# Scan stage of a two-layer state-space and expert kernel: two scans of 256 columns joined into one of 512, with a zero factor between the rows, and half of B's masked copies moved to ScalarE

## The chip, the core and the metric

The kernel runs on one core of a Trainium2 chip. Its time is the device time of one execution in microseconds (us), the median of the runs taken. TensorE has two clock levels, 1.2 and 2.4 GHz; the profile gives the granted clock of a stretch as a share of the upper one.

## The reference, cut to what matters

The program is two layers, each a token mixer and a mixture of experts, on 8 sequences (blocks) of 256 tokens with 128 features. The change touches the mixer of the first layer, a selective state-space model with 256 channels and 16 states per channel:

```python
pp = jnp.einsum('bld,ed->ble', X_main, W_ll) + b_ll
delta = jax.nn.softplus(pp[..., :D])
Bm = pp[..., D:D + N]
Cm = pp[..., D + N:]
A = -jnp.exp(A_log)
dA = jnp.einsum('bld,dn->bldn', delta, A)
A_bar = jnp.exp(dA)
zoh = (A_bar - 1.0) / dA
B_bar = zoh * (delta[..., None] * Bm[:, :, None, :])
U = X_main[..., None] * B_bar

def step(H, inp):
    Ab_t, U_t, C_t = inp
    H = Ab_t * H + U_t
    y_t = jnp.einsum('bn,bdn->bd', C_t, H)
    return (H, y_t)
_, Ys = lax.scan(step, H0, (A_bar.swapaxes(0, 1), U.swapaxes(0, 1), Cm.swapaxes(0, 1)))
X_gate = jax.nn.silu(jnp.einsum('bld,ed->ble', Xn, W_up2))
Y = Y_ssm * X_gate
```

`delta` cancels in `U`, since `zoh` times `delta` is (A_bar - 1) / A. The kernel therefore scans a shifted state, H plus x B / A, whose recurrence is "add a difference, multiply by the decay", and takes the shift off again at the end.

## The kernel before

Each engine has a program of its own, and semaphores order them; there is no scheduler, so an engine does its instructions in the order in which the code has them. The stage in question is called `main` on every engine. It goes through the 8 blocks b = 0 to 7, and in each through 16 steps s: a step has one half h = s % 2 of the channels (128 partitions) and one pair of states n = 2 (s // 2) and the next, called its two rows. Blocks alternate between two buffers (`par`); VectorE's and TensorE's loops over blocks 1 to 6 hold an odd and an even block.

A step passes through the engines like this:
- ScalarE makes the decays `abar` of the two rows, two exponentials of 256 columns (L1519), up to 8 steps ahead (it waits on `ab_free`).
- TensorE makes the differences x(t) B(t) - x(t-1) B(t-1) of both rows in one PSUM bank (`dw_bank`, three in turn), by two products (L1058, L1060) of the transposed block `xT` with `bd`, a table of identity-minus-shift matrices scaled by B. With fp32 operands a product shows as two passes in the profile. It waits on `ab_free` for the bank's last scan; in blocks with par 0 the first two steps wait for one scan more (`7 if s < 2 and par == 0 else 6`).
- VectorE scans the two rows one after the other (L508), each from the state 0.0, into `zb`. Then it multiplies the rows of the step before by C / A (`mult`, L471: two instructions where n2 = s // 2 is even, one where it is odd, in which case GpSimd multiplies the other).
- GpSimd adds the two rows (L1799), and TensorE sums them over the steps with the identity as weights (`y_sum`, L1028), six steps behind the scans.

Around this, within the steps of a block: TensorE transposes and projects the next block (`pro1` after step 1, `pro2`, L1006, after step 4; `pro2` waits until ScalarE has copied pro1's result, the last of these copies being L1472 in ScalarE's step 5), ScalarE scales rows of C that TensorE has broadcast (L1502), and GpSimd makes the next block's `bd` (L1778, 16 instructions of 258 columns a block). After the step 4 of a block VectorE finishes the block before (`finish`): x times `mcur` (L480), TensorE's sum in bank 5 minus that (L483, which waits for `p_free`, that is for the last `y_sum` of the old block, in TensorE's step 5), and the gate (L485). TensorE's first `y_sum` of the new block, in step 6, waits for L483 (`y_free`).

Ahead of the stage VectorE finishes `delta` (L460, eight instructions), and ScalarE starts the exponentials then.

## Time and profile before

| | us |
|---|---|
| median of 3 runs | 731.54 (727.35 to 732.69) |
| profiled execution, its own time | 730.27 |
| its span, from the first to the last instruction | 728.4 |
| granted TensorE clock, mean over the span | 0.899 |
| busy: TensorE / VectorE / GpSimd / ScalarE | 560.6 / 511.2 / 440.6 / 332.0 |
| all scans of L508 (256) | 161.1 |

The scan stage fills the span from about 118 to 379 us. A row of the order of time gives the start, the time from the first start to the last end, the engine, the line, what is written from what, the number of instructions that the row joins, and in brackets the idle time of the engine before it with what ended it, if it is above a fifth of a microsecond. A row of a group gives the number of instructions, the time they fill, the mean duration of one in ns, and the idle time of the engine in front of them.

### The profile page before, as it was taken

To read this page: it belongs to the slowest core of one execution; us is meant where nothing else is said; L and a number is where in the kernel's file an instruction comes from. 1 tells how busy PE (TensorE), PEld (TensorE's weight loads), DVE (VectorE), ACT (ScalarE), POOL (GpSimd) and SP (SyncE) were. 2 spreads that over 40 slices of the span, in tenths; PEclk is the share of its full clock that TensorE was granted. 3 is DMA by queue.
4 is the path that set the end of the run, shared out by engine and by line. 5 is a ranking of instruction groups with operands and counts; after the bars stand their busy time and mean duration, and the time that the engine had idled before them with its cause. 6 is when DMAs were issued, how large, how long until landed. Compare 5 with 4: busy or idle time off the path is not lost.

```text
span 728.4 us, 12967 instructions
## 1 busy us (share of the span) xinstructions
PE 560.6 (77%) x3447; PEld 412.7 (57%) x3448; DVE 511.2 (70%) x1215; ACT 332.0 (46%) x805; POOL 440.6 (60%) x541
## 2 busy tenths in 40 slices
PE   3598947998999899897858887507651798999991
PEld 3433425766766677675735565405410677999990
DVE  7666599999999899999966242466610467666664
ACT  2733595746666565575304242117500553444440
POOL 3200178999999999999786767841377001445551
PEclk9999988999999999999879999857755798999995
DMA  7998000000000000003004253779011010222115
GB/s 233 185 308 251 5 0 1 1 1 1 1 0 0 0 1 0 0 0 115 1 23 133 75 170 103 214 242 353 19 48 51 2 31 5 61 59 58 51 33 173
DMA packets 55016, 54.81 MB, mean 75 GB/s; under 512 B 7743, under 2 KB 44182, under 8 KB 53952
## 3 DMA queue, kind: packets, MB, share of 16 engines
q1 hardware_dynamic: 49584, 42.57, 19.7%
q0 software_dynamic: 5392, 11.76, 6.1%
q8 instruction: 18, 0.29, 0.2%
q14 instruction: 22, 0.18, 0.1%
HBM read 34.24 MB, written 21.12 MB: 76 GB/s over the span
## 4 chain that ended last, share of the span: by engine, by line
PE 40%; DVE 20%; POOL 14%; issue 8%; ACT 7%; another core or an unknown queue 6%; DMA 2%; DVEq 1%; SPq 0%; ACTq 0%; POOLq 0%
DVE arena L508 7%; PE bank L1369 6%; PE bank L1356 6%; POOL expert_rows L1840 5%; PE bank L1058 5%; PE bank L1060 4%; POOL bd L1787 4%; PE bank L1028 4%; DVE arena L471 2%; PE bank L963 2%; PE bank L998 2%; POOL arena L1799 2%; DVE bn L310 1%; PE bank L1213 1%
## 5 line engine op out<-in xcount | busy, mean ns | idle before, releaser
L508 DVE TENSOR_TENSOR_SCAN arena<-bank,arena 128x256 f32<-128x256 f32 x256 | 161.1, 668 | 5.3 <-issue 5.3
L1519 ACT ACTIVATE arena<-delta,nega 128x256 f32<-128x256 f32 (+1 forms) x256 | 107.6, 499 | 7.6 <-DVE delta L460 5.7
L1883 POOL DMA_INDIRECT pair_rows<-w1b,xnT x48 | 50.2, 1047 | 99.8 <-DVE w1b L773 83.9
L1799 POOL TENSOR_TENSOR arena<-arena 128x256 f32<-128x256 f32 x128 | 98.2, 771 | 19.1 <-DVE arena L471 14.0
L1058 PE MATMUL bank<-bd,xnw 128*128 128x258 f32 x256 | 84.6, 413 | 14.5 <-DVE arena L508 12.1
L1028 PE MATMUL bank<-arena,ident 128*128 128x256 f32 x256 | 79.2, 393 | 9.4 <-POOL arena L1799 5.7
L471 DVE SCALAR_TENSOR_TENSOR arena<-arena,inva,bank 128x256 f32<-128x256 f32 x192 | 82.7, 457 | 0.0
L1778 POOL TENSOR_TENSOR bd<-cfs,btok 128x258 f32<-128x258 f32 x128 | 79.3, 640 | 0.0
L1060 PE MATMUL bank<-bd,xnw 128*128 128x256 f32 x256 | 78.0, 387 | 0.0
L1058 PEld LDWEIGHTS bank<-bd,xnw 128*128 128x128 f32 x256 | 44.4, 193 | 37.9 <-DVE arena L508 19.5
L1502 ACT ACTIVATE hbuf<-bank,inva 128x256 f32<-128x256 f32 x64 | 26.8, 470 | 75.6 <-PE bank L1046 75.5
L1369 PE MATMUL bank<-arena,hbuf 128*128 x384 | 54.7, 285 | 0.8 <-issue 0.3
L1028 PEld LDWEIGHTS bank<-arena,ident 128*128 128x128 f32 x256 | 44.0, 195 | 18.0 <-POOL arena L1799 9.2
L1060 PEld LDWEIGHTS bank<-bd,xnw 128*128 128x128 f32 x256 | 49.8, 195 | 7.6
L1356 PE MATMUL bank<-xsT,xm 128*128 128x128 f32 x384 | 51.1, 276 | 0.6 <-DVE b1s L756 0.5
L1796 POOL TENSOR_TENSOR arena<-arena,hbuf 128x256 f32<-128x256 f32 x64 | 49.3, 770 | 0.9 <-DVE arena L471 0.8
L1840 POOL DMA_INDIRECT expert_rows<-gate,zbuf x32 | 41.2, 1288 | 12.8 <-issue 9.5
L1369 PEld LDWEIGHTS bank<-arena,hbuf 128*128 128x128 f32 x384 | 46.5, 191 | 3.6 <-issue 2.0
L1356 PEld LDWEIGHTS bank<-xsT,xm 128*128 128x128 f32 x384 | 46.6, 192 | 1.3 <-DVE b1s L756 0.8
L755 DVE COPY xm<-bd 128x512 f32 x48 | 20.5, 427 | 30.8 <-issue 29.6
L1751 POOL COPY hbuf<-xm 128x512 f32<-128x512 f32 (+1 forms) x8 | 4.8, 610 | 59.0 <-ACT gate L1446 59.0
L1787 POOL DMA_INDIRECT bd<-token_rows,zbuf x24 | 30.6, 1275 | 11.4 <-issue 7.0
(284 smaller groups left out, 1101.5 us busy)
## 6 DMA issues: line engine op xcount, KB each, us to landing
expert_rows<-bd SPq DMA_DIRECT2D x8, 1024.0 KB, 9.9
xnT<-expert_rows SPq DMA_DIRECT2D x4, 1024.0 KB
bd<-in_w SPq DMA_DIRECT2D x4, 1024.0 KB, 12.9
arena<-in_w SPq DMA_DIRECT2D x4, 1024.0 KB, 13.9
slots_in<-bd POOLq DMA_DIRECT2D x1, 3120.0 KB
xnT<-slots_in SPq DMA_DIRECT2D x48, 65.0 KB
xnw<-expert_rows SPq DMA_DIRECT2D x3, 1024.0 KB
bd<-in_w SPq DMA_DIRECT2D x8, 256.0 KB, 4.1
```

The source lines that it names most:

```text
L471: m = V.scalar_tensor_tensor(out=zb[:, s % 8, r, :], in0=zb[:, s % 8, r, :], scalar=inva[:, h, n:n + 1], in1=c_bank(n2)[:, r * L:(r + 1) * ...
L508: m = V.tensor_tensor_scan(zb[:, s % 8, r, :], dw_bank(par, s)[:, r * L:(r + 1) * L], abar[:, s % 8, r, :], 0.0, ALU.add, ALU.mult)
L1028: pe.matmul(Y[:, h * L:(h + 1) * L], ident[:, :], zb[:, s % 8, 0, :], start=(s == 0), stop=(s == 15), skip_group_check=True).then_inc(S["p ...
L1058: pe.matmul(o[:, :, 0:P + 1], xT[:, par, 0, h * P:(h + 1) * P], bd[:, par, 0, 2 * n2:2 * n2 + 2, :], start=True, stop=False, skip_group_ch ...
L1060: pe.matmul(o[:, :, P:L], xT[:, par, 1, h * P:(h + 1) * P], bd[:, par, 1, 2 * n2:2 * n2 + 2, 0:P], start=False, stop=True, skip_group_chec ...
L1356: m = pe.matmul(bank[2 * (u % 2) + c // 2][:, c % 2 * P:(c % 2 + 1) * P], w1s[:, u % 2, c * P:(c + 1) * P], xsT[:, u % 2, :], start=True, ...
L1369: m = pe.matmul(bank[6 + u % 2][:, 0:P], hT[:, u % 2, c * P:(c + 1) * P], w2r[:, bass.ds(e, 1), c, :], start=(c == 0), stop=(c == HC - 1))
L1519: m = nc.scalar.activation(abar[:, s % 8, r, :], delta[:, h, bass.ds(b * L, L)], ACT.Exp, scale=negs[:, h, n:n + 1])
L1778: m = nc.gpsimd.tensor_tensor(bd[:, par, c, n, :], bid[:, None, :].broadcast_to([P, 2, P + 1]), btok[:, par, c, n, None].broadcast_to([P, ...
L1787: nc.gpsimd.indirect_dma_start(out=xg[e][:, q, :], out_offset=None, in_=rows, in_offset=bass.IndirectOffsetOnAxis(ap=idx[:, 4 * e + q:4 * ...
L1799: nc.gpsimd.tensor_tensor(zb[:, s % 8, 0, :], zb[:, s % 8, 0, :], zb[:, s % 8, 1, :], ALU.add).then_inc(S["q_ready"], 1)
L1840: nc.gpsimd.indirect_dma_start(out=moe[e], out_offset=bass.IndirectOffsetOnAxis(ap=idx[:, 4 * e + q:4 * e + q + 1], axis=0), in_=ye[:, e % ...
```

## The change

Both rows of a step are scanned by one instruction of 512 columns. Each row of decays is followed by a column that is zero (513 columns a step instead of 512), so that the running state is multiplied by 0 where the second row begins. The first token of the first row is no column of the scan any more: its state is the instruction's starting value, an operand `begin` read per partition. `begin` is made from the tables `first` (once, by VectorE, ScalarE and GpSimd ahead of the stage) and from B and C at the block's first token, which two further small products in `pro2` broadcast (`starts`, five small GpSimd instructions a block). What that token gives to the sum is added to `mcur` (`first_terms`), and GpSimd's sum of the two rows has 255 columns. TensorE makes the differences by four products of 128 or 129 columns. The masked copies `bd` of the second 128 tokens are made by ScalarE (`half_bd`, two instructions a pair of states), those of the first by GpSimd. `finish` is taken apart into `b_terms` (step 2), `y_less` (step 4, ahead of the products of the step) and `gated_y` (step 5). The second copy after `pro2` (`pro_b` on ScalarE) moves from step 10 to 11, and A's exponential ahead of the logarithms.

```diff
-        abar = arena[:, 0:4096].rearrange("p (a b l) -> p a b l", a=8, b=2)
+        arena = sb("arena", [P, E1 * HID + 8])
+        abar = arena[:, 0:8 * (2 * L + 1)].rearrange("p (a c) -> p a c", a=8)
...
+            link.more(V.memset(abar[:, :, L:L + 1], 0.0))
+            dve.wait_ge(S["act_link"], 9)
+            for h in range(NH2):
+                link.more(V.tensor_tensor(first[:, :, 0, h, :], delta[:, h, 0:T:L][:, :, None].broadcast_to([P, NB, N // 2]),
+                                          nega[:, h, None, 0:N:2].broadcast_to([P, NB, N // 2]), ALU.mult))
             dve_at["delta"] = link.n
...
-            def finish(b, par):
-                dve.wait_ge(S["m_evac"], b + 1)
+            def b_terms(b, par):
+                dve.wait_ge(S["g_ready"], b * 6 + 9)
                 if later(b, 2):
                     dve.wait_ge(S["dn_ready"], b + 1)
                 link(V.tensor_tensor(yg[:, par, :, :], xm[:, :, bass.ds(b * L, L)], mcur[:, par, :, :], ALU.mult))
+            def y_less(b, par):
                 dve.wait_ge(S["p_free"], b * 16 + (16 + 8))
                 yf = yg[:, par, :, :].rearrange("p h l -> p (h l)")
                 link(V.tensor_tensor(yf, bank[5][:, :], yf, ALU.subtract))
                 dve.sem_inc(S["y_free"], 1)
+            def gated_y(b, par):
                 V.tensor_tensor(yg[:, par, :, :], yg[:, par, :, :], gate[:, :, bass.ds(b * L, L)], ALU.mult).then_inc(S["yg_ready"], 1)
...
-                    for r in range(2):
-                        m = V.tensor_tensor_scan(zb[:, s % 8, r, :], dw_bank(par, s)[:, r * L:(r + 1) * L], abar[:, s % 8, r, :],
-                                                 0.0, ALU.add, ALU.mult)
-                    m.then_inc(S["ab_free"], 1)
+                    if s == 0:
+                        dve.wait_ge(S["g_ready"], b * 6 + 4)
+                    V.tensor_tensor_scan(zj[:, s % 8, :], dw_bank(par, s)[:, :], abar[:, s % 8, 1:2 * L + 1],
+                                         begin[:, par, s % 2, s // 2:s // 2 + 1], ALU.add, ALU.mult).then_inc(S["ab_free"], 1)
+                    if s == 4 and later(b, 1):
+                        y_less(b - 1, 1 - par)
                     if s >= 1:
                         mult(b, s - 1)
                     elif later(b, 1):
                         mult(b - 1, 15)
-                    if s == 4 and later(b, 1):
-                        finish(b - 1, 1 - par)
+                    if s == 2 and later(b, 1):
+                        b_terms(b - 1, 1 - par)
+                    if s == 5 and later(b, 1):
+                        gated_y(b - 1, 1 - par)
...
                 for c in range(2):
-                    m = pe.transpose(M0[:, c * N:(c + 1) * N], bcur[:, par, c * P:(c + 1) * P], ident[0:N, 0:N])
+                    pe.transpose(M0[:, c * N:(c + 1) * N], bcur[:, par, c * P:(c + 1) * P], ident[0:N, 0:N])
+                for w, at in ((2, bcur), (3, ccur)):
+                    m = pe.matmul(M0[:, w * N:(w + 1) * N], at[:, par, 0:1].broadcast_to([N, P]), ident[0:N, 0:N], start=True, stop=True)
                 m.then_inc(S["pro_bt"], 1)
...
+                        pe.wait_ge(S["half_ready"], b * 8 + n2 + 1)
                     pe.wait_ge(S["ab_free"], b * 16 + s + (7 if s < 2 and par == 0 else 6))
-                    o = dw_bank(par, s)[:, :].rearrange("p (n t) -> p n t", n=2)
-                    pe.matmul(o[:, :, 0:P + 1], xT[:, par, 0, h * P:(h + 1) * P], bd[:, par, 0, 2 * n2:2 * n2 + 2, :],
-                              start=True, stop=False, skip_group_check=True)
-                    pe.matmul(o[:, :, P:L], xT[:, par, 1, h * P:(h + 1) * P], bd[:, par, 1, 2 * n2:2 * n2 + 2, 0:P],
-                              start=False, stop=True, skip_group_check=True).then_inc(S["dw_ready"], 1)
+                    o, n = dw_bank(par, s), 2 * n2
+                    x0, x1 = (xT[:, par, c, h * P:(h + 1) * P] for c in range(2))
+                    pe.matmul(o[:, 0:P], x0, bd[:, par, 0, n, 1:P + 1], start=True, stop=False, skip_group_check=True)
+                    pe.matmul(o[:, L:L + P + 1], x0, bd[:, par, 0, n + 1, :], start=False, stop=False, skip_group_check=True)
+                    pe.matmul(o[:, P - 1:L], x1, bd[:, par, 1, n, :], start=False, stop=False, skip_group_check=True)
+                    pe.matmul(o[:, L + P:2 * L], x1, bd[:, par, 1, n + 1, 0:P], start=False, stop=True,
+                              skip_group_check=True).then_inc(S["dw_ready"], 1)
...
+            def half_bd(b, par, n2):
+                if n2 == 0:
+                    act.wait_ge(S["pro_bte"], b + 1)
+                    if not (isinstance(b, int) and b < 2):
+                        act.wait_ge(S["dw_ready"], b * 16 - 16)
+                for n in (2 * n2, 2 * n2 + 1):
+                    m = nc.scalar.activation(bd[:, par, 1, n, :], bid, ACT.Copy, scale=btok[:, par, 1, n:n + 1])
+                m.then_inc(S["half_ready"], 1)
...
-                        m = nc.scalar.activation(abar[:, s % 8, r, :], delta[:, h, bass.ds(b * L, L)], ACT.Exp,
+                        m = nc.scalar.activation(abar[:, s % 8, r * (L + 1):r * (L + 1) + L], delta[:, h, bass.ds(b * L, L)], ACT.Exp,
                                                  scale=negs[:, h, n:n + 1])
                     m.then_inc(S["ab_ready"], 1)
                     if s in (5, 9, 13):
                         scaled_row(b, (s - 5) // 4)
                     if s == 1 and not (isinstance(b, int) and b == 0):
                         scaled_row(b - 1, 3)
+                    if s in (0, 1, 2, 4, 6):
+                        half_bd(b, par, (0, 1, 2, 4, 6).index(s) + 3)
...
-                        if s == 10:
+                        if s == 11:
                             pro_b(b + 1, 1 - par)
+                        if s > 12:
+                            half_bd(b + 1, 1 - par, s - 13)
 
             negs = nega
             pro_a(0, 0)
+            link(nc.scalar.activation(nega[:, :, :], nega[:, :, :], ACT.Exp))
+            link(nc.scalar.activation(nega[:, :, :], nega[:, :, :], ACT.Copy, scale=-1.0))
             act.wait_ge(S["exp_r"], 8)
             for c in range(8):
                 nc.scalar.activation(logs[c], exps[c], ACT.Ln, bias=1.0).then_inc(S["ln_r"], 1)
-            link(nc.scalar.activation(nega[:, :, :], nega[:, :, :], ACT.Exp))
-            link(nc.scalar.activation(nega[:, :, :], nega[:, :, :], ACT.Copy, scale=-1.0))
+            nc.scalar.activation(sm[:, 3, 0:1], colv[:, C_EPS:C_EPS + 1], ACT.Exp)
             pro_b(0, 0)
             pro_c(0, 0)
+            for n2 in range(3):
+                half_bd(0, 0, n2)
             act.wait_ge(S["dve_link"], dve_at["delta"])
+            nc.scalar.activation(first[:, :, 0, :, :], first[:, :, 0, :, :], ACT.Exp).then_inc(S["ln_r"], 1)
...
-                for c in range(2):
-                    m = nc.gpsimd.tensor_tensor(bd[:, par, c, n, :], bid[:, None, :].broadcast_to([P, 2, P + 1]),
-                                                btok[:, par, c, n, None].broadcast_to([P, 2, P + 1]), ALU.mult)
-                m.then_inc(S["bd_ready"], 1)
+                nc.gpsimd.tensor_tensor(bd[:, par, 0, n, :], bid[:, None, :].broadcast_to([P, 2, P + 1]),
+                                        btok[:, par, 0, n, None].broadcast_to([P, 2, P + 1]), ALU.mult).then_inc(S["bd_ready"], 1)
+            def starts(b, par):
+                pool.wait_ge(S["pro_bte"], b + 1)
+                if not (isinstance(b, int) and b < 2):
+                    pool.wait_ge(S["ab_free"], b * 16 - 8)
+                nc.gpsimd.tensor_tensor(begin[:, par, :, :], first[:, bass.ds(b, 1), :, :, :].rearrange("p o w h n -> p (o w h) n"),
+                                        btok[:, par, 2, None, 0:N:2].broadcast_to([P, 2 * NH2, N // 2]), ALU.mult
+                                        ).then_inc(S["g_ready"], 1)
+                pool.wait_ge(S["g_ready"], b * 6 + 4)
...
-                    nc.gpsimd.tensor_tensor(zb[:, s % 8, 0, :], zb[:, s % 8, 0, :], zb[:, s % 8, 1, :], ALU.add
+                    nc.gpsimd.tensor_tensor(zj[:, s % 8, L + 1:2 * L], zj[:, s % 8, L + 1:2 * L], zj[:, s % 8, 0:L - 1], ALU.add
                                             ).then_inc(S["q_ready"], 1)
+                    if s == 2:
+                        first_terms(b, par)
...
                         if s == 8 and not (isinstance(b, int) and b == 6):
                             pro_x(b + 2, par)
+                        if s == 7:
+                            starts(b + 1, 1 - par)
```

On VectorE, in block 7 from the scan of step 2 on, before (L508 is the scan, listed under another name of its instruction; L471 the products, L489 work for the experts, L480, L483, L485 `finish`):

```order
L508 SCALAR_TENSOR_TENSOR arena<-bank,arena 128x256 x2
L471 SCALAR_TENSOR_TENSOR arena<-arena,inva,bank 128x256 x2
L489 TENSOR_TENSOR xnT<-cfs,zbuf 128x2048
L508 SCALAR_TENSOR_TENSOR arena<-bank,arena 128x256 x2
L471 SCALAR_TENSOR_TENSOR arena<-arena,inva,bank 128x256
L508 SCALAR_TENSOR_TENSOR arena<-bank,arena 128x256 x2
L471 SCALAR_TENSOR_TENSOR arena<-arena,inva,bank 128x256
L480 TENSOR_TENSOR xnw<-xm,hbuf 128x512
L483 TENSOR_TENSOR xnw<-bank,xnw 128x512
L485 TENSOR_TENSOR xnw<-xnw,gate 128x512
```

And now (L523 is the scan, L480 the products, L489 `b_terms`, L495 `y_less`, L499 `gated_y`, L503 the experts' work):

```order
L523 SCALAR_TENSOR_TENSOR arena<-bank,begin,arena 128x512
L480 SCALAR_TENSOR_TENSOR arena<-arena,inva,bank 128x256 x2
L489 TENSOR_TENSOR xnw<-xm,hbuf 128x512
L503 TENSOR_TENSOR xnT<-cfs,zbuf 128x2048
L523 SCALAR_TENSOR_TENSOR arena<-bank,begin,arena 128x512
L480 SCALAR_TENSOR_TENSOR arena<-arena,inva,bank 128x256
L523 SCALAR_TENSOR_TENSOR arena<-bank,begin,arena 128x512
L495 TENSOR_TENSOR xnw<-bank,xnw 128x512
L480 SCALAR_TENSOR_TENSOR arena<-arena,inva,bank 128x256
L523 SCALAR_TENSOR_TENSOR arena<-bank,begin,arena 128x512
L480 SCALAR_TENSOR_TENSOR arena<-arena,inva,bank 128x256 x2
L499 TENSOR_TENSOR xnw<-xnw,gate 128x512
```

The subtraction stands one product earlier, right behind the scan of step 4, and the other two parts two steps before and one after.

On TensorE, in block 0 from step 4 on, before (L1058 and L1060 the differences, L1006 `pro2`, L1046 the rows of C):

```order
L1058 MATMUL bank<-bd,xnw 128x2x129
L1060 MATMUL bank<-bd,xnw 128x2x128
L1006 MATMUL bank<-ident,bcur 128x16 x2
L1058 MATMUL bank<-bd,xnw 128x2x129
L1060 MATMUL bank<-bd,xnw 128x2x128
L1046 MATMUL bank<-csp,selb 128x256 x2
```

And now (L1082 to L1085 the differences, L1026 and L1028 `pro2`, L1068 the rows of C):

```order
L1082 MATMUL bank<-bd,xnw 128x128
L1083 MATMUL bank<-bd,xnw 128x129
L1084 MATMUL bank<-bd,xnw 128x129
L1085 MATMUL bank<-bd,xnw 128x128
L1026 MATMUL bank<-ident,bcur 128x16 x2
L1028 MATMUL bank<-ident,bcur 128x16
L1028 MATMUL bank<-ident,ccur 128x16
L1082 MATMUL bank<-bd,xnw 128x128
L1083 MATMUL bank<-bd,xnw 128x129
L1084 MATMUL bank<-bd,xnw 128x129
L1085 MATMUL bank<-bd,xnw 128x128
L1068 MATMUL bank<-csp,selb 128x256 x2
```

The places are the same; each pair of products is four, and `pro2` has two more.

On ScalarE, at the start of block 0, before (L1519 the decays, L1502 the rows of C, L1465 to L1472 the copies for `pro2`):

```order
L1519 ACTIVATE arena<-delta,nega 128x256 x12
L1502 ACTIVATE hbuf<-bank,inva 128x256 x2
L1465 ACTIVATE xnw<-bank 128x512
L1466 ACTIVATE bcur<-bank,colv 16x256
L1468 ACTIVATE ccur<-bank,colv 16x256
L1472 ACTIVATE csp<-ccur 16x256
```

And now (L1588 the exponential of `first`, L1554 the decays, L1538 `half_bd`, L1527 the rows of C, L1490 the first copy):

```order
L1588 ACTIVATE first<-first 128x8x16
L1554 ACTIVATE arena<-delta,nega 128x256 x2
L1538 ACTIVATE bd<-cfs,btok 128x129 x2
L1554 ACTIVATE arena<-delta,nega 128x256 x2
L1538 ACTIVATE bd<-cfs,btok 128x129 x2
L1554 ACTIVATE arena<-delta,nega 128x256 x2
L1538 ACTIVATE bd<-cfs,btok 128x129 x2
L1554 ACTIVATE arena<-delta,nega 128x256 x4
L1538 ACTIVATE bd<-cfs,btok 128x129 x2
L1554 ACTIVATE arena<-delta,nega 128x256 x2
L1527 ACTIVATE hbuf<-bank,inva 128x256 x2
L1490 ACTIVATE xnw<-bank 128x512
```

Four pairs of masked copies and one exponential now stand ahead of the copies for `pro2`.

## Rows read from the trace of the kernel before

**Rows 1.** Busy time in a stretch: PE, PEld, DVE, ACT, POOL; clock; DMA.
```profile
200.00:250.00 50.00, 45.24 (x211) 32.63 (x210) 48.34 (x96) 30.84 (x77) 47.77 (x74) 1.00 0.00 0
```

**Rows 2.** VectorE in order of time, an even block.
```profile
181.82 1.27 DVE L508 TENSOR_TENSOR_SCAN arena<-bank,arena 128x256 f32<-128x256 f32 x2 [1.39 <-issue]
...
201.78 0.45 DVE L471 SCALAR_TENSOR_TENSOR arena<-arena,inva,bank 128x256 f32<-128x256 f32 x1
202.16 1.25 DVE L508 TENSOR_TENSOR_SCAN arena<-bank,arena 128x256 f32<-128x256 f32 x2
203.34 0.45 DVE L471 SCALAR_TENSOR_TENSOR arena<-arena,inva,bank 128x256 f32<-128x256 f32 x1
```

**Rows 3.** Groups of instructions by line and shape, VectorE, and the last of ScalarE.
```profile
L764 DVE TENSOR_SCALAR hbuf<-bank,b1s 128x128 f32<-128x128 f32 x96 | 28.9, 343 | 0.8 <-PE bank L1356 0.8
L727 DVE SCALAR_TENSOR_TENSOR xm<-xm,colv,delta 128x512 f32<-128x512 f32 x4 | 3.0, 751 | 0.1
L786 DVE TENSOR_TENSOR acc<-acc,xnw 128x512 f32<-128x512 f32 x4 | 2.8, 692 | 4.0 <-DMA z2p<-pair_rows 3.9
L617 DVE TENSOR_TENSOR_SCAN z2p<-bank,z2p 128x256 f32<-128x256 f32 x1 | 0.7, 691 | 1.3 <-PE bank L1188 1.3
L431 DVE CAST bd<-bank 128x128 int32<-128x128 f32 x1 | 0.3, 292 | 4.3 <-PE bank L951 4.3
L632 DVE TENSOR_TENSOR_SCAN esm<-esm 128x16 f32<-128x16 f32 x1 | 0.2, 191 | 0.0
...
L1627 ACT ACTIVATE xm<-xm 128x128 f32 x6 | 1.8, 305 | 0.0
```

**Rows 4.** VectorE in order of time, the end of a block, even and odd.
```profile
186.88 0.96 DVE L480 TENSOR_TENSOR xnw<-xm,hbuf 128x512 f32<-128x512 f32 x1
188.05 0.69 DVE L483 TENSOR_TENSOR xnw<-bank,xnw 128x512 f32<-128x512 f32 x1 [0.20 <-PE bank L1028]
...
217.71 0.73 DVE L480 TENSOR_TENSOR xnw<-xm,hbuf 128x512 f32<-128x512 f32 x1
218.48 0.69 DVE L483 TENSOR_TENSOR xnw<-bank,xnw 128x512 f32<-128x512 f32 x1
```

**Rows 5.** TensorE in order of time, up to each block's last sum.
```profile
176.60 0.70 PE L1058 MATMUL bank<-bd,xnw 128*128 128x258 f32 x2 [0.38 <-DVE arena L508]
...
185.96 0.26 PE L1006 MATMUL bank<-ident,bcur 16*128 16x16 f32 x2 [0.99 <-ACT csp L1472]
186.15 0.70 PE L1058 MATMUL bank<-bd,xnw 128*128 128x258 f32 x2
...
187.34 0.60 PE L1028 MATMUL bank<-arena,ident 128*128 128x256 f32 x2
...
217.70 0.60 PE L1028 MATMUL bank<-arena,ident 128*128 128x256 f32 x2
```

**Rows 6.** TensorE in order of time, passes of 256 and 128 columns.
```profile
197.36 0.60 PE L1058 MATMUL bank<-bd,xnw 128*128 128x258 f32 x2
197.79 0.59 PE L1060 MATMUL bank<-bd,xnw 128*128 128x256 f32 x2
...
643.73 1.06 PE L1356 MATMUL bank<-xsT,xm 128*128 128x128 f32 x8
```

**Rows 7.** ScalarE in order of time, step 5 of an odd block.
```profile
213.72 0.84 ACT L1502 ACTIVATE hbuf<-bank,inva 128x256 f32<-128x256 f32 x2 [4.48 <-PE bank L1046]
```

**Rows 8.** The stage's start in order of time: VectorE, GpSimd, TensorE.
```profile
109.31 7.90 DVE L460 TENSOR_TENSOR delta<-delta,arena 128x512 f32<-128x512 f32 x8
...
118.34 2.44 DVE L508 TENSOR_TENSOR_SCAN arena<-bank,arena 128x256 f32<-128x256 f32 x4 [1.14 <-issue]
...
126.51 1.26 DVE L508 TENSOR_TENSOR_SCAN arena<-bank,arena 128x256 f32<-128x256 f32 x2
...
110.51 8.88 POOL L1778 TENSOR_TENSOR bd<-cfs,btok 128x258 f32<-128x258 f32 x10
...
124.74 0.27 PE L1006 MATMUL bank<-ident,bcur 16*128 16x16 f32 x2 [2.67 <-ACT csp L1472]
```

73 lines of the change are left out of this document (50 added, 23 removed).

## The prediction

> **What bounds the kernel now.** I read the busy time by stretch first. In a stretch of 50 us in the middle of the scan stage VectorE is busy 48.34 us, GpSimd 47.77, TensorE 45.24 and ScalarE 30.84, at a granted clock of 1.00 [rows 1]. Three engines stand close together, so the next view is the order of time on VectorE [rows 2]: a step is a pair of scans (L508) and one or two products (L471), and each starts as the one before it runs out. The reader is to see that VectorE idles at two places of a block only. One is the third step of an even block, where the scan starts 1.39 us late. The other is the end of the block before (L480, L483, L485), done after the fifth step, where L483 starts 0.20 us late in an even block and without delay in an odd one [rows 4]. So VectorE sets the pace, and what TensorE takes counts only where VectorE waits for it.
>
> Where those two waits come from stands in TensorE's rows. In an even block TensorE may start the products of step 1 only when a scan has freed the bank (0.38 us of idle at 176.60). From there it runs without a break to the projection in step 4 (L1006), where it waits 0.99 us for ScalarE's copy, and the last sum of the old block (L1028) ends at 187.94 [rows 5]. L483 starts 0.11 us later. In the odd block that sum ends at 218.30 and L483 starts at 218.48 [rows 4, 5]. L483 is thus just in time: VectorE comes to it as TensorE is ready.
>
> **The scans.** A pair takes 1.18 us from its start to the start of the next instruction, 202.16 to 203.34, and each of the two 0.59 [rows 2]. The pair's own duration is 1.25, so one scan lasts 0.66 and the next instruction starts 0.07 before its end. Two other scans give the price of a column: 691 ns for 256 and 191 for 16 [rows 3], 2.08 ns each. Of the 0.59, 0.533 goes with the columns and 0.057 is paid per instruction. A scan of 512 columns pays the columns in full and the 0.057 once: the merge alone would give 128 x 0.057 = 7.3 us. But the first state, until now the constant 0.0, becomes an operand that is read per partition. An instruction on 128 columns from PSUM takes 343 ns with such an operand (L764) and 292 without (L431); one on 512 columns from SBUF 751 (L727) and 692 without (L786) [rows 3]: 51 and 59 ns. That is the price of what is saved, and no row shows a scan with such an operand. I take the scan at 1.18 us, a term of **0**, with -7.3 and +0.3 (59 ns on each of 128) as ends; I lean to the operand's full price because both pairs of rows agree.
>
> **The first-row sum moves ahead (L483, in the change y_less).** The first product with mcur goes to step 2, the subtraction stands before the product of step 4 instead of behind it, the gate goes to step 5. VectorE's work is the same, and both waits for its own result stay. But VectorE now comes to the subtraction earlier by one single product, 0.38 us (201.78 to 202.16 [rows 2]), and the signal that it waits for comes later:
> - Step for step TensorE now runs four products of 128 or 129 columns instead of two of 258 and 256. Eight passes on 128 columns take 1.06 us of which the last is 0.27 of its own length, 0.112 each; the four passes before take 0.217 each (197.36 to 197.79 for two) [rows 6]. 8 x 0.112 against 4 x 0.217 is +0.03 us a step, +0.15 for the five steps on the way.
> - The projection in step 4 gets two more products, four passes. Two passes of its kind took 0.19 (185.96 to the next products at 186.15 [rows 5]), so +0.38.
> In an even block VectorE reaches the subtraction at 181.82 + 5.06 (to L480, [rows 2, 4]) - 0.38 + 1.00 (L480 with the gap behind it) = 187.50; TensorE is ready at 188.05 + 0.53 = 188.58. That is 1.08 us of idle where 0.17 was, and as the scan of step 2 itself comes 0.06 later, +0.85. In an odd block it is 217.71 - 0.38 + 0.77 = 218.10 against 218.41 + 0.53 = 218.94, +0.84 over nothing. I take 0.8 for blocks 2 to 6: **+4.0**; blocks 1 and 7, where TensorE is further ahead, at nothing. The ends are 0 and +8. Queued behind the wait on VectorE are a product and every later scan; TensorE waits for the same instruction before its first sum of the new block, which is hidden as long as it is not late by more than one step. In even blocks the two products of steps 1 and 2 also lie ahead of the late scan: 3 x 0.06 = **+0.2**.
>
> TensorE in sum: 16 x 0.03 + 0.4 = 0.9 us a block (31 us), and it had 50 - 45.24 = 4.8 idle in 50 [rows 1], 3.0 a block. It stays off the path as long as a pass of 128 columns takes under about 0.125 us.
>
> **Half of B's masked copies go to ScalarE.** GpSimd loses 64 of its 128 instructions of 258 columns and gains six small ones a block. It was nearly full but nobody on the path waits for it, so this gives time only through what it no longer disturbs: L480 took 0.96 us in the even block and 0.73 in the odd one [rows 4], where the same shape takes 692 ns alone [rows 3]. I take **-0.8** for both instructions of that kind in all blocks, with 0 and -3.4 as ends. ScalarE gets 16 copies of 129 columns a block, 305 ns for 128 columns [rows 3], so about 4.9 us. In an odd block it idled 4.48 us in front of L1502 in step 5 [rows 7], where it waits for TensorE, and of the new pairs only three, 1.8 us, stand in the stretch before it (steps 1, 2 and 4). Hidden; if that cover were gone, the projection of step 4, and with it the subtraction above, would be late by the excess.
>
> Block 0 has no such cover. There ScalarE starts with the first scan, and four pairs (8 x 0.305 = 2.4 us) now stand ahead of the copy that TensorE waits for at 124.74 [rows 8]. The projection (0.19 + 0.38) and the products of step 5 (0.9) then end near 128.6, and VectorE, which took them at 126.51, wants them at 127.0 with the later start below: **+1.4**, ends 0 and +2.4.
>
> **The start.** Ahead of the first scan VectorE adds 8 times 512 columns in 7.90 us [rows 8], 0.98 each where 0.61 is the price alone (692 ns less the overlap of 0.07, [rows 3]), while GpSimd runs ten masked copies in 8.88. With five of them GpSimd is done at 114.95, and the last 2.3 of the sums gain 0.37 each: -0.85. New on the path are a memset and two small products on VectorE (0.5), one exponential of 128 columns on ScalarE (0.31, as L1627), four dependent small products on GpSimd (1.2 to 2.0, estimated from its 0.89 for 258 columns) and the signals between. Before, ScalarE's first exponentials filled 1.14 us there. So the first scan comes at 117.21 - 0.85 + 2.6 = 118.96 instead of 118.34 at worst, and I take **+0.5**, ends -0.5 and +1.5.
>
> **Sum**: 0 + 4.0 + 0.2 - 0.8 + 1.4 + 0.5 = +5.3 us. The profiled execution took 730.27 us (span 728.4), 1.3 under the median of the three runs, 731.54: 730.27 + 5.3 = **735.6 us**. What follows the stage is only shifted. A measurement of this kernel can hardly tell a difference of less than 1% from none, so faster means under 724.2 and slower over 738.9.
>
> **Rivals.**
> *The operand costs nothing.* Then a scan takes 1.124 us. In five blocks the five scans ahead of the wait gain nothing, since VectorE only waits longer, so 128 - 25 scans gain 0.057: -5.9, 729.7 us. For it: an operand might be fetched while the instruction before runs; against it the rows of L764 and L727. The Trainium skill ("VectorE: DVE Perf Modes", section "The TRN2 errata") says that the latency of an SBUF source is paid once per instruction, 58 cycles on VectorE, so that many small tiles pay it many times. By that rule one scan fewer a step would give, as an estimate, 60 ns or 7.7 us in all; the trace agrees on the fixed part (0.057 us) but not that nothing replaces it.
> *The wait does not come.* If TensorE's way to the last sum is not lengthened and 0.5 us are found on ScalarE's copies before it, the 4.0 go: 731.6 us.
> *Both, with all of GpSimd's disturbance gone* (-3.4, the start -0.5, block 0 at +0.5): 730.27 - 7.3 + 0.2 - 3.4 + 0.5 - 0.5 = 719.8 us, faster.
> *An operand off its word pair* (the slower side). A row of decays is now 513 columns long, and a scan reads from its second column on: in every other step, 64 in all, the stream starts on an odd word. The nearest row for a stream that runs slower is L480, 0.96 against 0.69 us on 512 columns [rows 3, 4]; a scan leaves each column twice the time of such an instruction, so I take half, 0.13 us a scan: 64 x 0.13 = 8.3, less 1.6 that only fills the wait of five blocks: 742.3 us. It decides from 0.05 us a scan on (738.9). Against it: the 2.08 ns a column may hide it wholly. The Trainium skill ("Vector Engine (DVE) Microarchitecture Reference", section "5.2 Measured stream behaviour on trn2") states that pairs that start on an odd word in both sources run at 1.30 ns a column instead of 1.054. As an estimate from that figure, 512 x 0.246 ns on 64 scans would be 8.1 us; no row here has such a start in SBUF.
> That the change does not do what it says would be a first scan that waits for its first state in every block: the states are made eight steps ahead on GpSimd, so I give it nothing.
>
> **How the numbers follow.** Chances: my forecast 0.40 (735.6, of which 0.10 lies over 738.9, where the wait is at its upper end or block 0 stalls in full), operand free 0.20 (729.7), no wait 0.12 (731.6), both with the disturbance gone 0.15 (719.8, of which 0.02 stays over 724.2), odd word 0.13 (742.3). Faster 0.13, same 0.30 + 0.20 + 0.12 + 0.02 = 0.64, slower 0.10 + 0.13 = 0.23. The range reaches from 725 to 743: it leaves out most of the fast corner and what lies above the odd-word case.
>
> **What would show it.** A scan with its successor at 1.18 us (1.12: operand free; over 1.23: odd word, and then in alternate steps only). An idle time of 0.8 to 1.0 us in front of the subtraction, released by TensorE's sum, in blocks 2 to 6. TensorE's passes at 0.112. The first scan near 118.8, and a late scan of step 5 in block 0. GpSimd's busy share falls and ScalarE's rises without a change of pace. I am wrong if VectorE's scans change their price by over 0.05 us, or if TensorE becomes dense and VectorE waits for its products in every step.

## The result, and the profile after

The changed kernel takes 740.58 us (median of 10 runs, 739.39 to 744.73) against 732.91 (10 runs) for the kernel before: a ratio of 1.0121, interval [1.0093, 1.015]. That lies in the predicted range and 5.0 above the predicted 735.6; it is slower by a little over 1%, where "within 1%" had been held likelier. Of the 5.0, 2.6 lie in the base: the forecast adds its terms to the one profiled execution of 730.27, and the median of ten runs is 732.91. The other 2.4 lie in the terms (+5.3 predicted, +7.7 between the medians). Executions of one kernel differ by more than that: the ten of the kernel before take 727.35 to 736.40 us, and of its executions beside the experiments those under 729 us have a mean granted clock of 0.896 to 0.907, those over 732.5 one of 0.886 to 0.897.

The profiled execution took 743.44 us, its span is 741.6. In the middle of the stage GpSimd is less busy than before and ScalarE more, as forecast, with the clock at its upper level [rows 1].

```profile
200.00:250.00 50.00, 45.74 (x314) 37.87 (x313) 48.98 (x70) 39.35 (x107) 43.66 (x73) 1.00 0.00 0
```

VectorE in order of time, an even block, two later scan rows, and the subtraction of an odd block (to be held against [rows 2, 4]; L523 is the scan, L480 the products, L489 `b_terms`, L495 `y_less`, L499 `gated_y`):

```profile
187.79 1.28 DVE L523 TENSOR_TENSOR_SCAN arena<-bank,begin,arena 128x512 f32<-128x512 f32 x1 [1.42 <-issue]
...
189.75 0.68 DVE L489 TENSOR_TENSOR xnw<-xm,hbuf 128x512 f32<-128x512 f32 x1
190.66 1.28 DVE L523 TENSOR_TENSOR_SCAN arena<-bank,begin,arena 128x512 f32<-128x512 f32 x1 [0.22 <-PE bank L1085]
...
194.45 0.69 DVE L495 TENSOR_TENSOR xnw<-bank,xnw 128x512 f32<-128x512 f32 x1 [0.94 <-PE bank L1050]
195.45 0.48 DVE L480 SCALAR_TENSOR_TENSOR arena<-arena,inva,bank 128x256 f32<-128x256 f32 x1 [0.31 <-DVE xnw L495]
195.85 1.28 DVE L523 TENSOR_TENSOR_SCAN arena<-bank,begin,arena 128x512 f32<-128x512 f32 x1
197.04 0.85 DVE L480 SCALAR_TENSOR_TENSOR arena<-arena,inva,bank 128x256 f32<-128x256 f32 x2
197.81 0.97 DVE L499 TENSOR_TENSOR xnw<-xnw,gate 128x512 f32<-128x512 f32 x1
...
202.22 1.27 DVE L523 TENSOR_TENSOR_SCAN arena<-bank,begin,arena 128x512 f32<-128x512 f32 x1
203.42 0.45 DVE L480 SCALAR_TENSOR_TENSOR arena<-arena,inva,bank 128x256 f32<-128x256 f32 x1
...
226.05 0.69 DVE L495 TENSOR_TENSOR xnw<-bank,xnw 128x512 f32<-128x512 f32 x1 [0.49 <-PE bank L1050]
```

And the gate of an even block before, to be held against L499:

```profile
188.97 0.82 DVE L485 TENSOR_TENSOR xnw<-xnw,gate 128x512 f32<-128x512 f32 x1 [0.23 <-DVE xnw L483]
```

A scan takes 1.20 us to the next start (202.22 to 203.42), where a pair took 1.18; the medians over the stage are 1.194 and 1.181. The subtraction waits 0.94 or 0.49 us for TensorE's last sum, and the product that now stands behind it waits another 0.31 for the subtraction itself. TensorE in that even block (L1026 the second projection, L1082 the first difference of a step, L1050 the sum):

```profile
190.40 0.60 PE L1050 MATMUL bank<-arena,ident 128*128 128x256 f32 x2
191.96 0.26 PE L1026 MATMUL bank<-ident,bcur 16*128 16x16 f32 x2 [0.96 <-ACT csp L1497]
...
192.60 0.49 PE L1082 MATMUL bank<-bd,xnw 128*128 128x128 f32 x2
...
193.81 0.60 PE L1050 MATMUL bank<-arena,ident 128*128 128x256 f32 x2
```

It stands 0.96 us for ScalarE's copies, as it stood 0.99 before [rows 5], and the two extra products push the rest back.

For [rows 8], the start of the stage and the scan of step 5 of block 0 on VectorE; then ScalarE's decays of step 5; then TensorE in block 0:

```profile
110.76 7.49 DVE L464 TENSOR_TENSOR delta<-delta,arena 128x512 f32<-128x512 f32 x8
...
120.64 2.46 DVE L523 TENSOR_TENSOR_SCAN arena<-bank,begin,arena 128x512 f32<-128x512 f32 x2 [1.99 <-POOL begin L1828]
...
131.24 1.28 DVE L523 TENSOR_TENSOR_SCAN arena<-bank,begin,arena 128x512 f32<-128x512 f32 x1 [2.26 <-ACT arena L1554]
```

```profile
125.23 0.90 ACT L1554 ACTIVATE arena<-delta,nega 128x256 f32<-128x256 f32 x2
```

```profile
123.99 0.39 PE L1085 MATMUL bank<-bd,xnw 128*128 128x128 f32 x2
128.62 0.26 PE L1026 MATMUL bank<-ident,bcur 16*128 16x16 f32 x2 [4.24 <-ACT csp L1497]
...
129.65 0.64 PE L1083 MATMUL bank<-bd,xnw 128*128 128x129 f32 x2
...
130.51 0.64 PE L1085 MATMUL bank<-bd,xnw 128*128 128x128 f32 x2
```

The scan at 131.24 is put down to ScalarE's decays, but those of step 5 had been done since 126.13. What ends just ahead of it is TensorE's last product of step 5 (130.51 + 0.64). And that product is slow: two passes 0.64 us from first start to last end, where the same line takes 0.39 at 123.99. The clock shows why; by stretch, of the same kernel (the granted clock is the third column from the end):

```profile
124.00:126.00 2.00, 0.38 (x4) 0.18 (x2) 2.00 (x4) 2.00 (x6) 0.77 (x2) 1.00 0.00 0
...
130.00:132.00 2.00, 2.00 (x11) 1.87 (x10) 0.76 (x1) 2.00 (x6) 2.00 (x4) 0.50 0.00 0
```

After 4.24 us of idling TensorE works at the lower of its two levels. The Trainium skill ("TensorE: Matmul & The Clock Gate", section "What's actually happening") says that an idle TensorE falls back to 1.2 GHz; the trace agrees.

One table holds what the traces of all kernels say, each of one profiled execution, in us. A block's time is from the start of its first scan to that of the next block's; "even" is the mean of blocks 2, 4 and 6, "odd" of 3 and 5; "stage" runs from the first scan's start to the last's. The last column is the ratio to the kernel before, with its 95% interval; the median of that kernel is 732.0 to 733.3 in the runs beside the others.

| kernel | block 0 | block 1 | even | odd | stage | median | ratio, interval |
|---|---|---|---|---|---|---|---|
| before | 27.62 | 30.89 | 32.30 | 30.48 | 250.98 | 732.91 | 1 |
| changed | 30.61 | 31.52 | 33.53 | 31.60 | 261.45 | 740.58 | 1.0121 [1.0093, 1.015] |
| e1, start 0.0 | 31.54 | 31.25 | 32.92 | 31.57 | 259.41 | 739.51 | 1.0096 [1.0064, 1.0128] |
| e2, finish back | 32.22 | 30.89 | 33.08 | 31.57 | 260.85 | 741.14 | 1.0129 [1.0081, 1.0176] |
| e3, copies first | 29.84 | 30.99 | 32.55 | 30.99 | 256.00 | 737.97 | 1.0097 [1.0063, 1.0131] |
| e4, block 0 | 27.82 | 31.52 | 33.53 | 31.60 | 258.64 | 739.24 | 1.0103 [1.0068, 1.0137] |
| e5, before, operand | 29.55 | 32.51 | 34.50 | 32.51 | 267.44 | 749.21 | 1.0225 [1.0172, 1.0278] |
| e6, before, split | 27.62 | 30.56 | 32.50 | 30.55 | 251.81 | 730.73 | 0.9992 [0.996, 1.0023] |
| e7, four edits | 27.82 | 30.99 | 31.50 | 30.99 | 250.78 | 731.07 | 1.0 [0.9967, 1.0032] |
| e8, before, two edits | 27.98 | 30.63 | 30.71 | 30.46 | 246.25 | 727.51 | 0.9944 [0.9913, 0.9975] |
| e9, TensorE kept busy | 29.45 | 31.51 | 33.53 | 31.60 | 260.26 | 742.64 | 1.015 [1.0124, 1.0176] |
| e10, split, two edits | 27.98 | 30.54 | 31.03 | 30.54 | 247.72 | 729.56 | 0.9952 [0.9928, 0.9977] |
| e11, split spent | 27.20 | 31.30 | 31.30 | 31.34 | 249.74 | 729.26 | 0.9964 [0.9943, 0.9985] |
| e12, spread | 26.80 | 29.78 | 29.98 | 30.03 | 240.63 | 720.77 | 0.984 [0.9804, 0.9877] |

Blocks 1 to 6 repeat to 0.02 us between kernels that differ elsewhere only (changed, e4, e9). Outside the stage that is not so: what follows the last scan's start takes 356.2 to 364.2 us in these profiles, and not by what was edited. Block 0 differs between executions too (30.61, 31.54 and 32.22 in the changed kernel, e1 and e2, whose instructions on TensorE and ScalarE are the same there). So a mechanism is read from blocks 1 to 6, and a median is good to some 2 us.

### The profile page after: what moved, and what is told of

Its sections match the earlier page's. It is cut to its first block, busy times and chain, and to the rows that moved or that the text cites. A ratio compares the mean times of both kernels' runs of the same rounds, so it can differ in the third digit from the quotient of the medians.

```text
span 741.6 us, 14142 instructions
## 1 busy us (share of the span) xinstructions
PE 570.7 (77%) x3991; PEld 441.6 (60%) x3992; DVE 513.0 (69%) x1090; ACT 369.6 (50%) x935; POOL 413.7 (56%) x528
## 4 chain that ended last, share of the span: by engine, by line
PE 25%; POOL 22%; issue 12%; DVE 11%; another core or an unknown queue 6%; ACT 3%; DMA 3%; DVEq 1%; SPq 0%; POOLq 0%; ACTq 0%
PE bank L1394 5%; POOL arena L1864 5%; PE bank L1381 4%; POOL expert_rows L1918 4%; POOL bd L1852 4%; POOL arena L1861 4%; DVE arena L523 3%; POOL bd L1820 2%; PE bank L1050 2%; PE bank L1082 2%; DMA xnw<-expert_rows 1%; DVE arena L480 1%; PE bank L1238 1%; PE bank L1083 1%
## 5 line engine op out<-in xcount | busy, mean ns | idle before, releaser
L523 DVE TENSOR_TENSOR_SCAN arena<-bank,begin,arena 128x512 f32<-128x512 f32 x128 | 162.9, 1274 | 10.1 <-issue 4.5
L1864 POOL TENSOR_TENSOR arena<-arena 128x255 f32<-128x255 f32 x128 | 96.3, 753 | 29.7 <-DVE arena L480 24.1
L1554 ACT ACTIVATE arena<-delta,nega 128x256 f32<-128x256 f32 (+1 forms) x256 | 111.3, 502 | 1.8 <-DVE arena L523 0.9
L480 DVE SCALAR_TENSOR_TENSOR arena<-arena,inva,bank 128x256 f32<-128x256 f32 x192 | 83.1, 459 | 2.1 <-DVE xnw L495 2.1
L1050 PE MATMUL bank<-arena,ident 128*128 128x256 f32 x256 | 79.0, 392 | 6.8 <-POOL arena L1864 6.4
L1082 PE MATMUL bank<-bd,xnw 128*128 128x128 f32 x256 | 56.2, 302 | 15.7 <-DVE arena L523 13.1
L1082 PEld LDWEIGHTS bank<-bd,xnw 128*128 128x128 f32 x256 | 44.3, 194 | 37.9 <-DVE arena L523 17.6
L1527 ACT ACTIVATE hbuf<-bank,inva 128x256 f32<-128x256 f32 x64 | 26.7, 469 | 53.5 <-PE bank L1068 53.5
L1083 PE MATMUL bank<-bd,xnw 128*128 128x129 f32 x256 | 51.0, 281 | 0.0
L1084 PE MATMUL bank<-bd,xnw 128*128 128x129 f32 x256 | 51.0, 282 | 0.0
L1085 PE MATMUL bank<-bd,xnw 128*128 128x128 f32 x256 | 50.8, 280 | 0.0
L1050 PEld LDWEIGHTS bank<-arena,ident 128*128 128x128 f32 x256 | 39.5, 195 | 11.0 <-POOL arena L1864 8.7
L1538 ACT ACTIVATE bd<-cfs,btok 128x129 f32<-128x129 f32 x128 | 44.0, 397 | 0.0
L1820 POOL TENSOR_TENSOR bd<-cfs,btok 128x258 f32<-128x258 f32 x64 | 43.3, 678 | 0.0
```

The source lines that it names most:

```text
L480: m = V.scalar_tensor_tensor(out=zb[:, s % 8, r, :], in0=zb[:, s % 8, r, :], scalar=inva[:, h, n:n + 1], in1=c_bank(n2)[:, r * L:(r + 1) * ...
L523: V.tensor_tensor_scan(zj[:, s % 8, :], dw_bank(par, s)[:, :], abar[:, s % 8, 1:2 * L + 1], begin[:, par, s % 2, s // 2:s // 2 + 1], ALU.a ...
L1050: pe.matmul(Y[:, h * L:(h + 1) * L], ident[:, :], zb[:, s % 8, 1, :], start=(s == 0), stop=(s == 15), skip_group_check=True).then_inc(S["p ...
L1082: pe.matmul(o[:, 0:P], x0, bd[:, par, 0, n, 1:P + 1], start=True, stop=False, skip_group_check=True)
L1083: pe.matmul(o[:, L:L + P + 1], x0, bd[:, par, 0, n + 1, :], start=False, stop=False, skip_group_check=True)
L1554: m = nc.scalar.activation(abar[:, s % 8, r * (L + 1):r * (L + 1) + L], delta[:, h, bass.ds(b * L, L)], ACT.Exp, scale=negs[:, h, n:n + 1])
```

## Experiments

### The price of the operand: e1 and e5

```diff
-  begin[:, par, s % 2, s // 2:s // 2 + 1], ALU.add, ALU.mult)
+  0.0, ALU.add, ALU.mult)
```

> The changed kernel with the constant 0.0 as the scan's first state in place of the operand (what the first token of a row with even state number gives to the state is left out). Theory, the operand's price eats the saved instruction: the scan's start to the next start falls from 1.19 to 1.12-1.13 us, and the time by 0.065 on the some 95 scans that do not only lengthen a wait, about 6 us, to 734-735. Rival, a scan of 512 columns takes 1.19 whatever its first state is (its length, or a row of decays that begins on an odd column): 1.19 stays, and the time within 1 us of the changed kernel's 740.6.

And on the kernel before:

```diff
-  0.0, ALU.add, ALU.mult)
+  zero1[:, 0:1], ALU.add, ALU.mult)
```

> The kernel before, each of its two scans a step begun from a column of zeros in SBUF instead of the constant 0.0. Theory, an operand as the first state costs 0.06 us per scan: a pair takes 1.30 us to the next start instead of 1.18, 256 x 0.06 = 15 us in all less what falls into waits, 746. Rival, the price belongs to the long scan alone: 1.18 stays, 732.

VectorE in order of time, e1 and then e5:

```profile
201.00 1.21 DVE L523 TENSOR_TENSOR_SCAN arena<-bank,arena 128x512 f32<-128x512 f32 x1
202.13 0.45 DVE L480 SCALAR_TENSOR_TENSOR arena<-arena,inva,bank 128x256 f32<-128x256 f32 x1
```

```profile
200.53 1.38 DVE L510 TENSOR_TENSOR_SCAN arena<-bank,zero,arena 128x256 f32<-128x256 f32 x2
201.84 0.45 DVE L473 SCALAR_TENSOR_TENSOR arena<-arena,inva,bank 128x256 f32<-128x256 f32 x1
```

1.13 instead of 1.20, and 1.31 instead of 1.18 for a pair. The medians of such steps are 1.133 against 1.194, and 1.302 against 1.181: the operand costs 0.06 us per scan in both, so it eats the 0.05 (1.181 - 1.133) that one instruction fewer gives. The rivals of a free operand and of a scan slowed by its length or its odd column fall. The time of e1 missed: blocks 1 to 7 gained 3.0 us in the trace, not 6, as VectorE comes to the same late sum earlier (its wait there grew from 4.1 to 6.1 us in six blocks), and block 0 took 0.9 more, with a granted clock of 0.59, 0.50, 0.50 and 0.70 in the four stretches of 2 us from 126 to 134 us, where the changed kernel had 1.00, 0.87, 0.50 and 0.77. In e5 the stage is 16.5 us longer; 256 operands account for 15.5 of them.

### The wait ahead of the subtraction: e2 and e3

```diff
-  if s == 4 and later(b, 1): y_less(b - 1, 1 - par)
   if s >= 1: mult(b, s - 1)
...
-  if s == 2 and later(b, 1): b_terms(b - 1, 1 - par)
-  if s == 5 and later(b, 1): gated_y(b - 1, 1 - par)
+  if s == 4 and later(b, 1): b_terms(b - 1, 1 - par); y_less(b - 1, 1 - par); gated_y(b - 1, 1 - par)
```

> The changed kernel with the three parts of the block's end back together behind the product of step 4, as before the change. Theory of the prediction, VectorE comes to the subtraction one product (0.38 us) too early: the wait ahead of it falls from 0.94 to about 0.5 in even and from 0.49 to about 0.1 in odd blocks, the 0.22 ahead of the scan of step 3 goes too, 2 to 3 us in all, 738. Rival, the place does not count because VectorE waits for the same signal anyhow and fills in nothing: the wait ends at the same time, under 0.5 us in all, 740.6.

```diff
+  if more and s == 5: pro_a(b + 1, 1 - par)
   if s in (5, 9, 13): scaled_row(b, (s - 5) // 4)
...
-  if more and s == 5: pro_a(b + 1, 1 - par)
```

> The changed kernel with ScalarE's four copies for the projection ahead of the scaled row of C in step 5 instead of behind it; nothing else. Theory, the signal that the subtraction waits for is late because TensorE stands 0.96 us in step 4 for these copies, which themselves stand behind a row of C that ScalarE waits 2.4 to 4.4 us for: the 0.96 goes, and with it nearly all of VectorE's wait ahead of the subtraction (4.1 us in six blocks): 736-737. Rival, TensorE is late because its products have become longer and it is dense: its idle time only moves, the subtraction starts within 0.2 us of where it did, 740.6. A third, the scaled row now comes late for GpSimd and VectorE waits for its sums instead: 740 or more.

The table of VectorE's waits between 145 and 345 us (what waits, for whom; us in total, times, longest): the changed kernel, e2, e3.

```profile
DVE xnw L495 <- PE bank L1050: 4.1, 6, 0.9
DVE arena L480 <- DVE xnw L495: 1.9, 6, 0.3
```

```profile
DVE xnw L495 <- PE bank L1048: 4.5, 6, 0.9
DVE xnw L499 <- DVE xnw L495: 1.4, 6, 0.2
```

```profile
DVE arena L523 <- issue: 4.3, 3, 1.4
DVE arena L480 <- DVE xnw L495: 1.9, 6, 0.3
```

In e2 the wait did not shrink (4.5): I had expected 0.94 to fall to 0.5, and 738 us; the median is 741.14. Yet an even block is 0.45 us shorter and block 1 0.63, an odd one only 0.03. The place costs something, but not as a longer wait: a product that stood ahead of the wait, and was covered, now stands behind it on the path. In an odd block the sum itself came 0.23 later after the block's start, and took the gain back. The stage is only 0.6 us shorter because block 0 took 1.6 more, with the clock at 0.50 from 128 to 134 us. In e3 the wait is gone from the table altogether; TensorE's projection no longer idles, an even block gains 0.98, an odd one 0.61, the stage 5.5. The median gains 2.6 only, and its interval overlaps that of the changed kernel; the gain is read from the trace. So ScalarE's order, there before the change too, is what the longer way to the sum was added to. What e3 leaves (0.31 behind the subtraction, 0.22 ahead of the scan of step 3) belongs to the new places.

### Block 0: e4 and e9

```diff
-  for n2 in range(3): half_bd(0, 0, n2)
+  for n2 in range(8): half_bd(0, 0, n2)
...
-  if s in (0, 1, 2, 4, 6):
+  if s in (0, 1, 2, 4, 6) and not (isinstance(b, int) and b == 0):
```

> The changed kernel with all eight pairs of ScalarE's masked copies for block 0 made ahead of the first decays, where ScalarE idled 3.87 us, instead of five of them between the decays. Theory, the wait of 2.26 us ahead of the scan of step 5 in block 0 is ScalarE's own work in front of its decays: it falls to under 0.3, -2.0 to -2.3 us, 738.4. Rival of the prediction, that scan waits for TensorE's products behind the projection: about 1.0 us of the wait stays, -1.2 us.

```diff
   if s == 4:
+      for _ in range(18 if first else 0):
+          pe.matmul(Y[:, 0:P], ident[:, :], ident[:, :], start=True, stop=True, skip_group_check=True)
       pro2(b + 1, 1 - par)
```

> The changed kernel; in block 0 alone TensorE does 18 products of identity by identity (their result is not used) in step 4 ahead of the projection, where it stood idle for 4.24 us. Theory, the idle time lets the granted clock fall to the lower level, so that the products of step 5 take 1.9 us instead of 0.9 and those after them too: with TensorE kept at work their passes take 0.112 us, the wait ahead of scan 5 falls from 2.26 to about 1.3, and block 0 from 30.6 to some 29.4 us. Rival, ScalarE's order alone makes scan 5 late and the clock does not count: block 0 stays at 30.6 or more. The time by the theory 739.4, by the rival 740.6.

TensorE in block 0, e4 and then e9:

```profile
125.81 0.27 PE L1026 MATMUL bank<-ident,bcur 16*128 16x16 f32 x2 [1.90 <-ACT csp L1497]
...
126.78 0.39 PE L1083 MATMUL bank<-bd,xnw 128*128 128x129 f32 x2
```

```profile
123.74 4.18 PE L1098 MATMUL bank<-ident 128*128 128x128 f32 x36
128.13 0.26 PE L1026 MATMUL bank<-ident,bcur 16*128 16x16 f32 x2 [0.21 <-ACT csp L1499]
...
129.10 0.39 PE L1083 MATMUL bank<-bd,xnw 128*128 128x129 f32 x2
```

VectorE in e9, the scan of step 5 of block 0:

```profile
130.03 1.28 DVE L523 TENSOR_TENSOR_SCAN arena<-bank,begin,arena 128x512 f32<-128x512 f32 x1 [1.53 <-ACT arena L1556]
```

In e4 block 0 takes 27.82 us, 2.8 less and a little more than expected, and scan 5 does not wait. In e9 ScalarE's copies come as late as before, only the clock is kept up: the products are fast again, scan 5 waits 1.53 us instead of 2.26, and the block takes 29.45. So of the 2.8 us the clock made 1.2 and the late copies 1.6 in these executions. The expectation of e9 holds in the trace. That of e4 named the gain but the wrong cause: the decays of step 5 were not late, as seen above; the masked copies ahead of them delayed the copies for the projection, and by these TensorE. Its rival named the right signal but left 1.0 us of the wait, where nothing stays, since with only 1.90 us of idling the clock stayed up too. The median of e9 (742.64) went the other way, by more than the edit could have cost there, and shows how little a median tells of 1 us.

### GpSimd relieved: e6 and e10

On the kernel before, `half_bd` on ScalarE and one of the two products of `pro_bd` left on GpSimd:

```diff
-  for c in range(2):
-      m = nc.gpsimd.tensor_tensor(bd[:, par, c, n, :], ...)
-  m.then_inc(S["bd_ready"], 1)
+  nc.gpsimd.tensor_tensor(bd[:, par, 0, n, :], ...).then_inc(S["bd_ready"], 1)
```

> The kernel before with only the second half of B's masked copies made by ScalarE (block 0's ahead of the stage, the copy after the projection in step 11); scans, products and the block's end as before. Theory of the prediction, GpSimd's disturbance of VectorE goes: 0.8 us of L480 and L485, between 0 and 3.4, and 0.85 at the start; ScalarE has room; about 731 against 732.2. Rival, the copies on ScalarE make the four copies for the projection late and TensorE's last sum with them: slower, 734 or more.

VectorE in e6, the end of an even block, for [rows 4]:

```profile
187.61 0.69 DVE L480 TENSOR_TENSOR xnw<-xm,hbuf 128x512 f32<-128x512 f32 x1
188.78 0.69 DVE L483 TENSOR_TENSOR xnw<-bank,xnw 128x512 f32<-128x512 f32 x1 [0.48 <-PE bank L1028]
189.70 1.22 DVE L485 TENSOR_TENSOR xnw<-xnw,gate 128x512 f32<-128x512 f32 x1 [0.23 <-DVE xnw L483]
```

The disturbance of L480 is gone (0.96 to 0.69), and nothing is won: the wait behind it grows from 0.20 to 0.48, and L485 takes 1.22 instead of 0.82, likely by the GpSimd products that now run beside it. The stage is 0.8 us longer. The median is where I expected it, 730.73, but not by the mechanism that I gave, and within the interval it is the same as before. e10 adds the two edits of e8 below.

> The kernel before with ScalarE making half of the masked copies and with ScalarE's copies for the projection first and the irregular place of the banks moved; scans in pairs from 0.0. Theory, what is taken off GpSimd is worth nothing by itself: the stage 246 to 247.5 us, the time that of the same kernel without the split, 727.5, within 1.5. Rival, GpSimd, busy 48.5 of 50 us there, had been holding VectorE: 725 or less.

The busy times of 50 us in e8 and then e10 (GpSimd is the fifth engine):

```profile
200.00:250.00 50.00, 46.06 (x219) 33.98 (x218) 49.39 (x98) 32.96 (x82) 48.65 (x75) 1.00 0.00 0
```

```profile
200.00:250.00 50.00, 46.06 (x217) 33.42 (x216) 49.03 (x97) 41.58 (x113) 41.10 (x60) 1.00 0.00 0
```

GpSimd's busy time falls from 48.65 to 41.10, the stage is 247.72 against 246.25, the medians 729.56 and 727.51. That is worth nothing by itself, as the theory said, though the stage is 0.2 and the median 0.6 us beyond what I had allowed; a busy share near 1 was no bound.

### Versions with the waits taken out: e7, e8, e11, e12

The edit that e7 and e8 share beside e3's moves the one place where TensorE has a bank less:

```diff
-  return bank[(s + par) % 3]
+  return bank[(s + par + (par and s > 12)) % 3]
...
-  pe.wait_ge(S["ab_free"], b * 16 + s + (7 if s < 2 and par == 0 else 6))
+  pe.wait_ge(S["ab_free"], b * 16 + s + (7 if par and s in (13, 14) else 6))
```

e7 also has e4's edit, and issues the two extra products of `pro2` after the sum of step 5.

> The changed kernel with ScalarE's copies for the projection first, block 0's masked copies ahead of the stage, the two extra products of the projection behind TensorE's step 5, and the third bank's irregular place moved from steps 0 and 1 of even blocks to steps 13 and 14 of odd ones, so that TensorE is not one scan short where it does the first projection. Theory: -5.3 (the wait ahead of the subtraction), -2.8 (block 0), -4.2 (the scan of step 2 in three even blocks, 1.42 each): the stage from 261.5 to 249, 728-729. Rival, VectorE waits at steps 13 and 14 instead or TensorE becomes dense: the 4.2 stay, 732-733.

> The kernel before with two of these four edits, ScalarE's copies for the projection first and the irregular place of the three banks moved; scans in pairs from 0.0. Theory, the joined scan is worth nothing and only these waits count: -4.2 (late scan of step 2) and -0.6 (the wait of 0.2 in three even blocks): the stage from 251.0 to 246, 727.5, and so as fast as the changed kernel with the same edits or faster. Rival, the joined scan is worth something once TensorE is on time: slower than that kernel.

e7 comes down to the time of the kernel before, but misses the 728 to 729 expected by 2 us, as its stage misses the 249: the late scan keeps 0.4 of its 1.42 us, and an odd block stays at 30.99, 0.5 above that of before, as in e3. The same two edits without the change (e8) reach 727.51, a stage 4.5 us shorter than e7's. With the waits gone the change as a whole still costs time, and its scan with the operand takes 1.194 us to the next start (median in e7) against 1.181 for the pair in e8: the joined scan is worth nothing, as e8's theory said.

What GpSimd has won must be spent. e11 lets it multiply the second row of steps 8 and 9, by a row that ScalarE scales (against e10, cut):

```diff
+  GS = (1, 3, 4, 5, 7)
...
-  for r in range(1 if n2 % 2 else 2):
+  for r in range(1 if n2 in GS else 2):
```

> The kernel of e10 with the time that GpSimd won spent: in two more steps of a block (8 and 9) GpSimd instead of VectorE multiplies the second row, by a row that ScalarE scales (two more copies a block). Theory, VectorE sets the pace and loses two products of 0.38 us a block: -6.1 us in all, 721.5, the stage about 241. Rival, TensorE (46.4 of 50 us busy) or GpSimd becomes dense: at most -2, 725.5.

VectorE and, in the second view, TensorE of e11 (L513 the scan, L1033 the sum, L1003 the first projection, L1064 and L1066 the differences):

```profile
213.24 1.27 DVE L513 TENSOR_TENSOR_SCAN arena<-bank,arena 128x256 f32<-128x256 f32 x2 [1.48 <-ACT arena L1536]
```

```profile
203.19 0.70 PE L1033 MATMUL bank<-arena,ident 128*128 128x256 f32 x2 [0.47 <-POOL arena L1821]
...
210.18 1.90 PE L1003 MATMUL bank<-hbuf,wll 128*16 128x256 f32 x8
212.01 0.70 PE L1064 MATMUL bank<-bd,xnw 128*128 128x258 f32 x2
212.55 0.59 PE L1066 MATMUL bank<-bd,xnw 128*128 128x256 f32 x2
```

The theory missed: one wait of 1.5 us a block ate both products (0.76 us) and more, so that a block takes 0.3 to 0.8 us longer than in e10. TensorE's products of step 2 end at 213.14, right ahead of the scan, behind a stretch of projection that TensorE reached late, after waiting for GpSimd's sums. That these waits alone make it late is argued, not shown: e12, against e11, changes several things at once.

```diff
-  GS = (1, 3, 4, 5, 7)
+  GS = (1, 2, 3, 5, 7)
...
-  if s == 1: pro1(b + 1, 1 - par)
-  if s == 4: pro2(b + 1, 1 - par)
+  if s in (1, 2, 3): pro1(b + 1, 1 - par, (s - 1,))
+  if s == 6: pro2(b + 1, 1 - par)
```

> The kernel of e11 with the second row that GpSimd multiplies taken from steps 4 and 5, where GpSimd idled 1.2 us and more, instead of 8 and 9; with TensorE's first projection divided over steps 1, 2 and 3 instead of in one stretch of 2.4 us in step 1; with the second projection in step 6, behind the last sum of the old block; and ScalarE's copies for it behind the scaled row of C again, since nothing hurries there. Theory, in e11 the two products taken from VectorE came back as one wait of 1.5 us a block ahead of the scan of step 2, because TensorE comes to its long stretch late by the sums that GpSimd owes it: the wait goes, a block takes 29.8 to 30.2 us instead of 31.3, the stage 240 to 242, the time 720-722. Rival, TensorE is the bound by now at some 47 of 50 us: blocks of 30.5 or more, 726 or more.

The busy time of e12 in the same stretch, and all of VectorE's waits from 145 to 345 us:

```profile
200.00:250.00 50.00, 47.09 (x222) 34.14 (x220) 49.11 (x96) 42.54 (x115) 43.84 (x64) 1.00 0.00 0
```

```profile
DVE xnw L490 <- DVE xnw L488: 1.6, 7, 0.2
DVE arena L513 <- issue: 0.7, 4, 0.2
```

720.77 us, ratio 0.984 [0.9804, 0.9877]: it beats both kernels. Blocks, stage and time lie where I expected them. It has the split of the copies in it, and not the joined scan. What each of its edits is worth was not tried.

## Why the prediction was off, step by step

In the trace the change costs 11.3 us: 10.47 in the stage and 0.85 at its start. By the terms of the sum (those in the trace are rounded and add up to some 11.4):

| term | predicted | in the trace | from |
|---|---|---|---|
| scans | 0 (-7.3 to +0.3) | +1.7 | 0.013 a step more, 128 times |
| subtraction and late scan | +4.2 | +5.6 | the growth from step 0 to step 6 less the scans' part: 4.9 in blocks 2 to 6, 0.7 in 1 and 7 |
| GpSimd's disturbance | -0.8 | +0.5 | a conversion of block 7 takes 0.72 instead of 0.24 |
| block 0 | +1.4 (0 to +2.4) | +2.8 | 30.61 - 27.62, less 0.2 of scans |
| start | +0.5 | +0.85 | 2.39 from the end of the sums to the first scan instead of 1.13, the sums 0.41 shorter |

- *The scans*: the mechanism holds, the size does not. One instruction fewer saves 0.048 us (1.181 - 1.133) instead of 0.057, and the operand, priced from other instructions at 0.051 to 0.059, costs 0.060; the difference is small, but comes 128 times, and is past the upper end that I gave. No scan was slowed by an odd column. The Trainium skill's estimate in the prediction ("VectorE: DVE Perf Modes", section "The TRN2 errata"), 60 ns for each instruction saved, is near what the joined scan gives in e1 (48 ns); as the prediction doubted, it is not what remains once the operand is there.
- *The subtraction*: sized at 0.85 for an even block, measured 1.0. The parts: the subtraction, just behind TensorE's sum, comes 0.48 us later after the block's start (194.45 - 182.77 against 188.05 - 176.85), predicted 0.53; the product behind the wait 0.38, as predicted; 0.08 more since that product waits 0.31 for the subtraction's result where the gate waited 0.23; and the gate, a step later, takes 0.97 instead of 0.82. The scans' 0.08 up to there are in this and in their own term. Blocks 1 and 7, put at nothing, paid 0.4 and 0.2. My reading of the cause was incomplete: TensorE's longer way was added to a wait for ScalarE that stood in the prediction's own rows and could have been turned off (e3).
- *GpSimd's disturbance* failed as a gain: what L480 wins is lost in the wait behind it (e6), which the prediction's own rule, count only what ends last, should have said.
- *Block 0* is the step whose account lacked a part. The order was right: four pairs of copies ahead of the projection, the products of step 5 late. Their duration was not: "the products of step 5 (0.9)" took 1.9 (129.26 to 131.15), because TensorE idled 4.24 us ahead of them and came back at a granted clock of 0.50; in e9, at 1.00, they took 1.2. The prediction has no term for the clock.
- *The start* went as described, 0.35 over.

The sum by the trace is 11.3 us, the medians differ by 7.7. That the median fell into the range is therefore in part luck: scans, GpSimd and block 0 all came out past the slow end given for them, and 11.3 on top of the median before, 732.91, would be 744.2, above the upper end of 743. The two profiled executions lie 2.6 under and 2.9 over their kernels' medians; 1.45 us of their difference arose before the start of the stage and 0.4 behind it. Why an execution is longer or shorter outside the stage was not settled. Block 0's clock does not fall alike in all of them: e2, with the same instructions on TensorE and ScalarE there, stayed at the lower level for longer and took 32.22 us.

## What to carry to other kernels

Joining two instructions saves one fixed cost; if the joined one needs an operand read per partition where a constant stood, price that operand first, since here it cost as much as was saved. When an instruction is moved ahead of a wait, what it passed moves from before the wait to behind it: count it in full. And look at who makes the late signal late: two lines moved on another engine took 5.5 us off the stage, half of what the change had added to it. Freed time on an engine off the path gave nothing (e6, e10) until work was moved to it and the long stretches of another were divided (e12).

## What the runs showed of the hardware

- TensorE's clock: after 3.52 (e3), 4.24 (changed) and 4.36 us (e1) of idling its products ran at the lower level, two passes of 128 columns in 0.64 instead of 0.39 us from first start to last end; after 1.90 (e4) and 2.67 us [rows 8] at the upper. An idle time can so be paid for a second time behind it: about 1.2 us in block 0 (e9).
- A first state read per partition costs VectorE's scan 0.06 us, at 256 columns (0.0605) as at 512 (0.061); an odd first column in SBUF costs it nothing that shows (in the changed kernel the 64 scans of even steps and the 64 of odd steps both last 1.27 us on average).
- The conversion of block 7 on VectorE (L510, 128x4) took 0.72 us beside a GpSimd product that began 0.04 us earlier:

```profile
369.67 0.72 DVE L510 CAST zbuf<-zbuf 128x4 int32<-128x4 f32 x1
```

```profile
369.63 0.73 POOL L1861 TENSOR_TENSOR arena<-arena,hbuf 128x256 f32<-128x256 f32 x1
```

It ends 0.03 us behind that product, and 0.02 to 0.03 us behind such an instruction end all 28 of these conversions that begin while GpSimd works, two in the stage of each of the 14 kernels. 25 of them take 0.72 us as this one does, those that begin near the end of a GpSimd sum less (0.24 in the kernel before, where GpSimd's sum ran from 356.95 to 357.68 and the conversion from 357.45 to 357.70; 0.25 in e8, 0.50 in e12). That the conversion waits for the GpSimd instruction follows from these times; no run was made for it.
